# A fused attention and ternary MLP kernel: a new order of the side work, and VectorE's chains cut into pieces

### What does this kernel compute?

```python
def reference(x, ctx, wq, bq, wk, bk, wv, bv, wo, bo, w_gate, w_up, w_down):   # float32
    # x (16, 256, 128), ctx (16, 1601, 96), 16 heads of 8, MLP width 512
    h = layernorm(x)
    q, k, v = h @ wq + bq, ctx @ wk + bk, ctx @ wv + bv        # split into heads
    attn = softmax(q @ k.T / sqrt(8))                           # per batch and head
    x = x + (attn @ v) @ wo + bo
    h = layernorm(x)
    # act_quant: round(h * 127 / max|row|) to int8 levels; weight_quant: ternary by mean|w|
    g = silu(bitlinear(h, w_gate)) * bitlinear(h, w_up)
    return x + bitlinear(g, w_down)                             # bitlinear = act_quant(h) @ weight_quant(w).T
```

### Which lines change?

`STAGE_AT` gets a new order: `k0` goes from unit 3 to 1, `x`, `q`, `v0` and `v2` come earlier, `k2`, `k3`, `xq` and `out0` come later, and `h0` goes from 39 to 35, next behind the flag. On VectorE the taking of `k0` and the LayerNorm statistics of `x` stand ahead of `copy_acc(f, 1)`. `quantise_x` is cut into `normalise_x`, `scale_x` and `round_x`, and `quantise_h` into `largest_h`, `scale_h` and `round_h`, with takings between them; `x_bias` is cut off `x_normal`. The arithmetic stays as it is. Left out at the end of the diff is the tail behind the last batch, which calls the same pieces one after the other.

```diff
--- before.py
+++ after.py
@@ -71,10 +71,10 @@
 
 
 
-STAGE_AT = {"k0": 3, "out1": 5, "k1": 7, "o": 9, "wo": 11, "k2": 13, "k3": 15, "x": 17, "xq": 19, "gate0": 21,
-            "q": 23, "up0": 25, "v0": 27, "v1": 29, "bound": 31, "flag": 33, "out0": 35, "gate1": 37, "h0": 39,
-            "up1": 41, "v2": 43, "v3": 47, "h1": 49, "down": 51}
-MAXIMUM_AT = STAGE_AT["out0"]
+STAGE_AT = {"k0": 1, "out1": 5, "k1": 7, "o": 9, "wo": 11, "x": 13, "k2": 15, "q": 17, "k3": 19, "v0": 21,
+            "xq": 23, "gate0": 25, "up0": 27, "v1": 29, "bound": 31, "flag": 33, "h0": 35, "v2": 37, "out0": 39,
+            "gate1": 41, "up1": 43, "v3": 45, "h1": 49, "down": 51}
+MAXIMUM_AT = STAGE_AT["h0"]
 STAGE_ORDER = sorted(STAGE_AT, key=STAGE_AT.get)
 
 MLP_ORDER = ["out1", "o", "wo", "xq", "down"]
@@ -722,7 +722,7 @@
                         if prep and u == STAGE_AT[f"k{i}"]:
                             make_k(n, i, stage_use(b, f"k{i}"))
                     if prep and u == MAXIMUM_AT:
-                        exact_maximum(n, 1 - par, stage_use(b, "out0"))
+                        exact_maximum(n, 1 - par, stage_use(b, "h0"))
                     for i in range(len(V_STEPS)):
                         if prep and u == STAGE_AT[f"v{i}"]:
                             make_v(n, i, stage_use(b, f"v{i}"))
@@ -871,11 +871,11 @@
                 dve.wait_ge(x_loaded, DMA * (n + 1))
                 moments_of(x_in, stats, moments, var_eps, var_ready)
 
-            def x_normal(n, par):
+            def x_bias(par):
+                dve.tensor_tensor(x_bo[:, par, :, :], x_in[:, :, :], bo_sb.unsqueeze(1).to_broadcast([P, TH, E]), ALU.add)
+
+            def x_normal(n):
                 dve.wait_ge(rstd_ready, n + 1)
-                if is_first(n):
-                    dve.wait_ge(consts_in, DMA)
-                dve.tensor_tensor(x_bo[:, par, :, :], x_in[:, :, :], bo_sb.unsqueeze(1).to_broadcast([P, TH, E]), ALU.add)
                 normalise(xn, x_in, moments, rstd).then_inc(xn_ready, 1)
 
             def take_x(n):
@@ -988,16 +988,19 @@
                 dve.reciprocal(scale[:, :], unit[:, :])
                 dve.drain()
 
-            def quantise_x(f):
-
+            def normalise_x(f):
                 dve.wait_ge(rstd2_ready, f + 1)
                 normalise(xn2, x2, moments2, rstd2)
+
+            def scale_x():
                 dve.drain()
                 dve.tensor_reduce(x_max[:, :], xn2[:, :, :], AX.X, ALU.max, apply_absolute_value=True)
                 dve.drain()
                 scale_of(x_max, x_unit, x_scale)
                 dve.tensor_scalar(x_scale[:, :], x_scale[:, :], QMAX, None, ALU.mult)
                 dve.tensor_scalar(x_unit[:, :], x_unit[:, :], 1.0 / QMAX, None, ALU.mult)
+
+            def round_x():
                 dve.drain()
                 dve.tensor_scalar(gate_half[:, :], x_unit[:, :], half_gate[:, 0:1], None, ALU.mult)
                 dve.tensor_scalar(up_unit[:, :], x_unit[:, :], w_mean[:, 1:2], None, ALU.mult)
@@ -1028,10 +1031,13 @@
                 if bank is stage:
                     taken.then_inc(stage_free, 1)
 
-            def quantise_h(f, *halves):
+            def largest_h(*halves):
                 cols = slice(halves[0], halves[-1] + 1)
                 dve.drain()
                 dve.tensor_reduce(h_max[:, cols], hid[:, cols, :], AX.X, ALU.max, apply_absolute_value=True)
+
+            def scale_h(*halves):
+                cols = slice(halves[0], halves[-1] + 1)
                 dve.drain()
                 dve.tensor_tensor(h_max[:, cols], h_max[:, cols], h_unit[:, cols], ALU.mult)
                 dve.drain()
@@ -1039,6 +1045,9 @@
                 dve.scalar_tensor_tensor(out=h_scale[:, cols], in0=h_scale[:, cols], scalar=QMAX, in1=h_unit[:, cols],
                                          op0=ALU.mult, op1=ALU.mult)
                 dve.tensor_scalar(out_unit[:, cols], out_unit[:, cols], down_unit[:, 0:1], None, ALU.mult)
+
+            def round_h(*halves):
+                cols = slice(halves[0], halves[-1] + 1)
                 dve.drain()
                 for t in halves:
                     dve.tensor_scalar(hid[:, t, :], hid[:, t, :], h_scale[:, t:t + 1], MAGIC, ALU.mult, ALU.add)
@@ -1070,7 +1079,9 @@
             def prepare(n, par):
                 x_moments(n)
                 split_k(0)
-                x_normal(n, par)
+                x_normal(n)
+                dve.wait_ge(consts_in, DMA)
+                x_bias(par)
                 split_k_again(0)
                 split_k(1)
                 dve.tensor_scalar(mask16[:, :], minus_mask, -1.0, None, ALU.mult)
@@ -1114,13 +1125,15 @@
 
             def iteration(b, par, mlp, prep):
                 n, f, other = b + 1, b - 1, 1 - par
+                if prep:
+                    take_k(n, 0)
+                    x_moments(n)
+                else:
+                    skip(1)
                 if mlp:
                     copy_acc(f, 1)
                 if prep:
-                    take_k(n, 0)
-                    x_moments(n)
-                else:
-                    skip(1)
+                    x_normal(n)
                 if mlp:
                     take_out(f, 1)
                 else:
@@ -1131,69 +1144,85 @@
                     skip(1)
                 if mlp:
                     take_o(f)
+                    take_wo(f, other)
+                else:
+                    skip(2)
+                if prep:
+                    take_x(n)
+                    x_bias(other)
+                    take_k(n, 2)
+                else:
+                    skip(2)
+                if mlp:
+                    normalise_x(f)
+                if prep:
+                    take_q(n)
+                    take_k(n, 3)
+                else:
+                    skip(2)
+                if mlp:
+                    scale_x()
+                if prep:
+                    take_v(n, other, 0)
                 else:
                     skip(1)
                 if mlp:
-                    take_wo(f, other)
+                    round_x()
+                    take_xq(f)
                 else:
                     skip(1)
                 if prep:
-                    x_normal(n, other)
-                    take_k(n, 2)
-                    take_k(n, 3)
-                else:
-                    skip(2)
-                if mlp:
-                    quantise_x(f)
-                if prep:
-                    take_x(n)
-                else:
-                    skip(1)
-                if mlp:
-                    take_xq(f)
-                else:
-                    skip(1)
+                    reach_of_q(n)
                 if mlp:
                     take_gate(f, 0)
-                else:
-                    skip(1)
-                if prep:
-                    take_q(n)
-                else:
-                    skip(1)
-                if mlp:
                     take_up(f, 0)
                 else:
-                    skip(1)
+                    skip(2)
                 if is_first(b):
                     sum_weights()
                 copy_acc(b, 0)
+                if mlp:
+                    largest_h(0)
                 if prep:
-                    take_v(n, other, 0)
-                    reach_of_q(n)
                     take_v(n, other, 1)
+                else:
+                    skip(1)
+                if prep:
                     take_bound(n)
+                else:
+                    skip(1)
+                if mlp:
+                    scale_h(0)
+                if prep:
                     take_flag(n)
                     exact_maximum(n, other)
                     split_shift(n)
                 else:
-                    skip(4)
+                    skip(1)
+                if mlp:
+                    round_h(0)
+                    take_hq(f, 0)
+                else:
+                    skip(1)
+                if prep:
+                    take_v(n, other, 2)
+                else:
+                    skip(1)
                 take_out(b, 0)
                 if mlp:
-                    quantise_h(f, 0)
                     take_gate(f, 1)
-                    take_hq(f, 0)
                     take_up(f, 1)
-                    quantise_h(f, 1)
+                    largest_h(1)
                 else:
                     ternary_weights()
-                    skip(2)
+                    skip(1)
                 if prep:
-                    take_v(n, other, 2)
                     take_v(n, other, 3)
                 else:
-                    skip(2)
+                    skip(1)
                 if mlp:
+                    scale_h(1)
+                    round_h(1)
                     take_hq(f, 1)
                     take_down(f)
                 else:
...
```

More of the change, by code:

```diff
@@ L1116, in iteration @@
                 n, f, other = b + 1, b - 1, 1 - par
-                if mlp:
-                    copy_acc(f, 1)
                 if prep:
@@ L1123, in iteration @@
```

(33 more changed lines are left out.)

### What does the profiler show before the change?

The page is one execution under the profiler, slowest core; times in us unless marked ns, Lnnn a source line. Parts: engine busy times, 40 slices in busy tenths (PEclk is TensorE's granted clock), DMA queues, the critical chain, the costliest instruction groups (busy, mean ns, idle before and its releaser), DMA issues.

```text
span 1044.7 us, 20815 instructions
## 1 busy us (share of the span) xinstructions
PE 890.1 (85%) x7946; PEld 326.6 (31%) x7946; DVE 525.9 (50%) x1698; ACT 814.9 (78%) x884; POOL 185.9 (18%) x220
## 2 busy tenths in 40 slices
PE   6399889898888979888898988989888897988982
PEld 4133233333323333233333323323332332323321
DVE  6143554545555454555545455454545545455335
ACT  3289779787877979788787878978787787878990
POOL 0120303012030210303021030302203021130000
PEclk8599999999999999999999999999999999999995
DMA  5965634717455281634718263471734528263000
GB/s 110 196 104 95 108 60 81 119 37 123 73 86 86 60 126 52 108 63 88 110 50 127 59 105 64 90 110 37 129 70 81 88 61 122 55 112 55 7 1 10
DMA packets 83220, 86.72 MB, mean 83 GB/s; under 512 B 9267, under 2 KB 79508, under 8 KB 83092
## 3 DMA queue, kind: packets, MB, share of 16 engines
q1 hardware_dynamic: 81574, 84.73, 48.0%
q0 software_dynamic: 1536, 0.54, 0.3%
HBM read 60.04 MB, written 25.18 MB: 82 GB/s over the span
## 4 chain that ended last, share of the span: by engine, by line
PE 63%; DVE 14%; ACT 9%; issue 9%; DVEq 3%; DMA 2%; SPq 0%; POOL 0%; POOLq 0%
PE acc L627 30%; PE scores L611 15%; ACT probs L488 8%; PE stage L523 5%; PE stage L532 4%; DVE xn L866 2%; PE stage L640 2%; DVE gate_act L1019 2%; DVE x_scale L999 1%; ACT gate_tanh L493 1%; PE stage L548 1%; DVE v_ones L851 1%; DVE acc_sb L954 1%; PE stage L555 1%; PE stage L687 1%
## 5 line engine op out<-in xcount | busy, mean ns | idle before, releaser
L488 ACT ACTIVATE probs<-scores 128x1024 f32<-128x1024 f32 (+1 forms) x832 | 790.4, 1029 | 192.0 <-PE scores L611 191.8
L627 PE MATMUL acc<-probs,v_ones 128*18 128x512 f32 (+1 forms) x3328 | 453.4, 612 | 4.3 <-ACT probs L488 3.8
L611 PE MATMUL scores<-q_rows,k_rows 50*128 50x256 bf16 (+1 forms) x3328 | 261.7, 276 | 17.4 <-DMA q_rows<-s_scratch 15.6
L611 PEld LDWEIGHTS scores<-q_rows,k_rows 50*128 50x128 bf16 (+1 forms) x3328 | 131.8, 97 | 392.4 <-issue 371.2
L421 POOL TENSOR_TENSOR rstd<-var_eps,minus_half 128x2 f32<-128x2 f32 x32 | 24.0, 749 | 375.4 <-DVE var_eps L862 375.4
L627 PEld LDWEIGHTS acc<-probs,v_ones 128*18 128x18 f32 (+1 forms) x3328 | 59.0, 96 | 101.1 <-issue 41.1
L431 POOL DMA_DIRECT2D s_scratch<-shift_parts x16 | 8.9, 558 | 366.7 <-DVE shift_parts L948 366.7
L532 PE MATMUL stage<-kv_sb,y_t 97*128 97x128 f32 (+1 forms) x390 | 59.6, 292 | 14.0 <-DVE v_ones L851 14.0
L807 DVE TENSOR_SCALAR_CACHE_REDUCE k<-stage 128x512 f32<-128x512 f32 (+1 forms) x60 | 34.5, 576 | 69.6 <-PE stage L523 69.6
L954 DVE COPY acc_sb<-acc 114x512 f32<-114x512 f32 x32 | 22.1, 692 | 71.6 <-PE acc L627 71.6
L523 PE MATMUL stage<-y_t,kv_sb 97*128 97x512 f32 (+1 forms) x120 | 58.1, 567 | 0.0
(11 more groups left out here) (127 smaller groups left out, 638.7 us busy)
## 6 DMA issues: line engine op xcount, KB each, us to landing
k_rows<-k_scratch SPq DMA_DIRECT2D x192, 128.0 KB, 4.8
k_rows<-k_scratch SPq DMA_DIRECT2D x96, 144.2 KB, 5.6
k_scratch<-k_parts SPq DMA_DIRECT2D x32, 384.0 KB, 5.5
y_t<-ctx_t SPq DMA_DIRECT2D x15, 600.4 KB, 4.8
k_scratch<-k_parts SPq DMA_DIRECT2D x16, 432.8 KB, 6.9
q_rows<-q_scratch SPq DMA_DIRECT2D x96, 64.0 KB, 2.4
q_scratch<-q_parts SPq DMA_DIRECT2D x16, 192.0 KB, 6.7
x_in<-x SPq DMA_DIRECT2D x16, 128.0 KB, 4.7
```

Of the source, the lines that this page charges most:

```text
L488: act.activation(probs[0:n, u % PROBS, :], scores[0:n, SLOTS[par][u], :], ACT.Exp, scale=SCORE_SCALE).then_inc(exped, 1)
L611: last = pe.matmul(scores[0:KEYS[t], SLOTS[par][u], a * BANK + i * SQ:a * BANK + (i + 1) * SQ], k_rows[rows, par, p, t * P:t * P + KEYS[t] ...
L627: last = pe.matmul(acc[32 * c:32 * c + VW, :], v_ones[0:n, par, t, g * STRIPS + c, :], pair, start=(t == 0), stop=(t == TILES - 1))
```

### How long did it take before?

| | before |
|---|---|
| time, median of 3 runs | 1047.61 us (1045.12 to 1051.56) |
| the profiled execution: its own time, its span | 1046.77 us, 1044.7 us |
| mean granted clock of TensorE | 0.956 |
| busy: PE, ACT, DVE, POOL | 890.1, 814.9, 525.9, 185.9 us |
| exponentials (L488): busy, mean, idle before | 790.4 us, 1029 ns, 192.0 us |
| values (L627) and scores (L611) on PE: busy | 453.4 and 261.7 us |
| one LayerNorm statistic, DVE: L857 and L860, twice each, mean | 286 and 167 ns |
| rounding of one hidden half, DVE L1044 and L1046, 128x512, mean | 486 and 427 ns |

### Faster or slower?

The kernel now needs 5.2% more time.

The changed kernel takes 1101.09 us (median of 4 runs, 1099.43 to 1102.95), against 1046.87 us of the kernel before (4 runs, the three of the table above and one more): a ratio of 1.052, 95% interval 1.0491 to 1.0548.

The account below looks back on a forecast made before the run. The prediction took TensorE, held up in its own order by VectorE, as the bound. Per batch 2.5 us gained against 3.4 added, net 0.9, 13 us over 14 batches: 1047.6 + 10 to 13, about 1058 us, range 1027 to 1077.

Parts of the forecast that it names:

- only the sum of TensorE's stalls counts: Whole kernel: the time TensorE stands at a stage or at `values` is what is lost; moving heavy stages alone gains nothing.
- The sum for the stalls: TensorE's stalls per batch: 2.5 us gained, 3.4 added, net 0.9 us slower, 13 us over 14 full batches.
- The stall at `xq`: TensorE at `xq`, behind `round_x` and the taking of `v0`: of 2.7 us a batch 1.8 stay, a gain of 0.9.
- the two new stalls: TensorE at `values` of a new batch, 1.7 us, and at `h0` behind the flag, 1.4 us: together 3.1.
- the waits for a gate's tanh: TensorE's two waits for a gate's tanh stay, each with another stage behind it.
- small waits behind `k1` and `k2`: TensorE behind `k1` and `k2`: 0.3 us added, bringing the added stalls from 3.1 to 3.4 us.
- The copy of `acc` behind the taking of `k0`: `values` of a new batch waits for `copy_acc(f, 1)`, about 3.3 us behind the `k0` matmul: a new stall of 1.7 us.
- `h0` next behind the flag: TensorE at `h0`: `round_h` and part of `scale_h` come between the shift and the stage, a new stall of about 1.4 us.
- The stalls at `v1` and at the bound: TensorE at `v1` and the bound: 1.6 us a batch should go, since `reach_of_q` moves away from between the takings.

### Why was the prediction wrong?

The forecast was slower, 1058 us, within 1027 to 1077; measured were 1101.09 us, 5.2% over the kernel before. The direction was right and the size was not.

**The main cause: the clock of TensorE.** The change made TensorE stand at other places, for somewhat longer, and behind these stalls its clock was granted at 1.2 GHz instead of 2.4 for 187 us of the run instead of 92. The same 7,946 matmuls took 930.5 us instead of 890.1, and these 40.4 us are over two thirds of the 56.3 us by which the span grew; the idle time grew by 15.9 us alone. Three runs show that this hangs on the standing. With the stage `v2` put between the flag and `h0`, so that VectorE had time to round the hidden half, the kernel took 1063.67 us; TensorE then sat idle for 146.8 us, less than the 154.6 of the kernel before, and what was left of the loss was matmul time (912.2 against 890.1 us). With useless matmuls put in where TensorE waited for `xq` and `h0` the kernel became faster than the changed one, 1088.66 us with 32.3 us more matmul work, since the clock stayed at full behind `h0` and the kernel's own matmuls took 15 to 20 us less. In either run no half-clock stretch began behind `h0`, where the changed kernel had 13. And with the stall at the first `values` of a batch taken away the kernel took 1058.4 us, with about 23 us less idle and about 21 us less matmul time.

The Trainium skill, TensorE: Matmul & The Clock Gate, Part 1, says that a monitor of activity sets the clock gate by how busy the array has been recently, with half and full rate as the two states. The traces agree with the two states (0.51 and 1.00 in the windows) and with the dependence on activity (13 half-clock stretches behind `h0`, none with that wait filled by matmuls).

**The step that failed** was "only the sum of TensorE's stalls counts". It priced a stall at its own length, and no term stood for the matmuls behind it, which ran at half the clock: 40.4 us, on top of the idle time. The sum for the stalls held, 0.9 us net in each of 14 batches, 13 us, against 15.9 us more idle time; but that was partly luck, since its terms missed both ways. The stall at `xq` gave back 0.5 us a batch more than forecast, while the two new stalls were 0.2 and 0.3 us longer and the waits for a gate's tanh, which were to stay as they were, grew from 2.0 to 2.5 us a batch. The 0.3 us for small waits behind `k1` and `k2` were not seen.

**The copy of `acc` behind the taking of `k0`**, forecast as a new stall of 1.7 us a batch, measured 15.1 / 8 = 1.9 us. Putting the copy back in front brought nothing (1100.17 us), because VectorE then held up the stage `k1` instead, by 15.0 / 8 = 1.9 us: in `x_normal` it waited 0.83 us for GpSimd's inverse root and then took 1.37 us beside GpSimd's key splitting. Only with `x_normal` moved behind the taking of `k1` as well did the stall go: 1058.4 us, 42.7 less than the changed kernel. The stall itself explains 14 x 1.9 = 27 of that; the clock gave the rest.

**`h0` next behind the flag**, forecast as a new stall of 1.4 us, measured 2.4 us with the 0.6 to 0.7 that the load of the flag takes in either kernel, so about 1.7.

**The stall at `xq`**, where 1.8 of 2.7 us should stay: 1.3 stayed. The rounding (`round_x`) does stand behind the taking of `v0`, as forecast; with three operations fewer on VectorE ahead of it 0.9 us still stayed. **The stalls at `v1` and at the bound** went, as forecast (1.6 us a batch).

**Not settled:** which stall is followed by a half-clock stretch. In the kernel before, TensorE stands at `xq` for about 2.7 us in each of 14 batches, and the clock fell behind it in nine. The second `values` matmuls behind that stall, in two neighbouring batches of the kernel before:

```profile
498.19 1.05 PE L627 MATMUL acc<-probs,v_ones 128*18 128x512 f32 x8
...
560.22 1.91 PE L627 MATMUL acc<-probs,v_ones 128*18 128x512 f32 x8
```

Nor does a stall's own length decide it. The stall at the first `values` of a batch, 1.9 us, was followed by a stretch in 2 of 14 batches of the changed kernel, but in 10 once the stall at `h0` was filled with matmuls or taken away. With the stall at the first `values` taken away, the stretches behind `xq` and `up0` went from 12 to 1, though these waits stayed as they were. So a stall that is taken away changes which of the others are followed by half clock. Batch length and the place of the stalls changed together in these runs, and none held one of them fixed.

### What carries over to other kernels?

Where TensorE sets the pace, price a new stall by its own length and by the matmuls behind it, and read from the windows whether the granted clock falls there: compare busy time for an equal count of matmuls, since a clock that falls hides in "busy". Follow a stall that is taken away to the next place where the same engine's chain ends last; it may only have moved. Don't expect the clock's share to go with the one stall that is cured: here it partly moved behind another. A chain of VectorE between a flag and the next use of a single bank needed a whole other stage in between here (1063.67 instead of 1101.09 us).

### What did the runs show of the hardware?

- More matmuls can take less time: 1088.66 us with 32.3 us of useless ones, 1101.09 us without.
- Half-clock stretches came in the middle of a busy kernel: TensorE was busy for 85% of the span in both kernels, and had stood for 1.26 to 2.66 us just before most of the changed kernel's stretches. Its 7,946 matmuls took 40.4 us more than in the kernel before.
- The same stalls gave different half-clock times: 187 us in one order, 139 us with one stall fewer and three unchanged. That kernel's ten runs also spread from 1049.73 to 1070.58 us, with mean granted clocks from 0.942 to 0.922, where 13 runs of the kernel before on the same chip kept to 1041.11 to 1049.3 us.
- VectorE's two normalising operations of 128x128 (L866) took 1.37 us together while GpSimd ran its subtraction of 128x512 (1.08 us), and 0.60 us with GpSimd idle. In the kernel with the copy put back alone the first of them began at 434.84, just behind GpSimd's at 434.78, and ended only behind it. Beside GpSimd's inverse root, 128x2, they took 0.60 us as well (kernel before, 300.92 us). The Trainium skill, SBUF — State Buffer, Who interferes with whom, says that VectorE's `tensor_scalar` in a two-port mode and GpSimd's operations exclude each other on a shared pair of ports; the trace agrees for the subtraction, with these numbers, and not for the small inverse root. That these operations ran in such a mode no run here shows.
